# Corner products of a banded attention as stacked bf16 parts, and the five programs written out group by group

### Which function is being tuned?

```python
idx = jnp.clip(pos[None, :] - pos[:, None], -MAX_REL, MAX_REL) + MAX_REL
rk2 = rel_k[idx]
rv2 = rel_v[idx]
attn1 = jnp.einsum('bhqd,bhkd->bhqk', q, k)
attn2 = jnp.einsum('bhqd,qkd->bhqk', q, rk2)
attn = jax.nn.softmax((attn1 + attn2) / scale, axis=-1)
w1 = jnp.einsum('bhqk,bhkd->bhqd', attn, v)
w2 = jnp.einsum('bhqk,qkd->bhqd', attn, rv2)
x = (w1 + w2).transpose(0, 2, 1, 3).reshape(B, S, E)
out = x @ Wo.T + bo
```

### What was edited?

The corners are loaded three times, one under the other, on 96 partitions, with the left and the right corners in two slots. VectorE transposes them in blocks of 32, and GpSimd splits them into three bf16 parts (first part, rest, rest of the rest), one for each 32 partitions. A constant of ones and zeros on 96 partitions, the weights of the new products, adds the three parts and puts them in their 32 rows of a full 128-row result. The loops of all five engines become Python loops, so every group is written out and the counts that engines wait for are constants.

```diff
-        side = sb("side", [P, 2, HG * TPC, HP], F32)
+        side = sb("side", [HP * PARTS, 2, HG * TPC, HP], F32)
+        corner = sb("corner", [HP * PARTS, 2, HG * TPC, HP], F32)
+        cparts = sb("cparts", [HP * PARTS, 2, 2, HG * TPC, HP], BF16)
+        pick = sb("pick", [HP * PARTS, 2, P], BF16)
...
+                if last or qc:
+                    hold(s_corner, val(go, QC, qc))
+                for j in range(PARTS):
+                    sp.dma_start(side[HP * j:HP * j + HP, 0, :, :],
+                                 bass.AP(edge.tensor, edge.offset, [[SIDE, HP], [P * SIDE, HG * TPC], [1, HP]])).then_inc(s_side, 16)
+                    sp.dma_start(side[HP * j:HP * j + HP, 1, :, :],
+                                 bass.AP(skew.tensor, o + (P - HP) * PITCH + P, [[PITCH, HP], [SPAN, HG * TPC], [1, HP]])
+                                 ).then_inc(s_side, 16)
...
-                    pe.wait_ge(s_side[qc % 2], val(go, 16 * QC, 32 * (qc // 2 + 1)))
+                    pe.wait_ge(s_split, val(go, 4 * QC, 4 * (qc + 1)))
...
-                for h in (2 * pair, 2 * pair + 1):
-                    for qt, rows, place, pick in ((kt + 1, P - HP, 0, 0), (kt - 1, 0, P - HP, P - HP)):
-                        if TPC * qc <= qt < TPC * (qc + 1):
-                            place += P * qt - CH * qc
-                            mm = pe.matmul(st[rows:rows + HP, h, place:place + HP], side[:, qc % 2, TPC * h + qt - TPC * qc, :],
-                                           ident[:, pick:pick + HP], start=False, stop=True, skip_group_check=True,
-                                           tile_position=(0, rows))
+                for edge, qt in enumerate((kt + 1, kt - 1)):
+                    if TPC * qc <= qt < TPC * (qc + 1):
+                        place = P * qt - CH * qc + edge * (P - HP)
+                        for h in (2 * pair, 2 * pair + 1):
+                            mm = pe.matmul(st[:, h, place:place + HP], pick[:, edge, :],
+                                           cparts[:, qc % 2, edge, TPC * h + qt - TPC * qc, :],
+                                           start=False, stop=True, skip_group_check=True)
...
-            with pe.Fori(0, B * NG - 1) as g:
-                chunk((g, 0), 1, PLAN_C1)
-                chunk((g, 0), 2, PLAN_C2)
-                chunk((g, 0), 3, PLAN_A)
-                chunk((g, 1), 0, PLAN_B)
+            for g in range(B * NG - 1):
+                chunk((0, g), 1, PLAN_C1)
+                chunk((0, g), 2, PLAN_C2)
+                chunk((0, g), 3, PLAN_A)
+                chunk((0, g + 1), 0, PLAN_B)
...
+            def split_corners(go, qc):
+
+                done = [val(go, 4 * QC, 4 * qc + i + 1) for i in range(4)]
+                parts = cparts[:, qc % 2, :, :, :]
+                pool.wait_ge(s_corner, val(go, QC, qc + 1))
+                pool.sem_inc(s_seen, 1)
+                pool.tensor_copy(parts, corner[:, :, :, :]).then_inc(s_split, 1)
...
+                pool.tensor_tensor(corner[0:2 * HP, :, :, :], corner[0:2 * HP, :, :, :], parts[0:2 * HP], ALU.subtract
+                                   ).then_inc(s_split, 1)
...
+                pool.tensor_copy(parts[0:2 * HP], corner[0:2 * HP, :, :, :]).then_inc(s_split, 1)
...
+                pool.tensor_tensor(parts[rows], corner[rows, :, :, :], parts[rows], ALU.subtract).then_inc(s_split, 1)
...
+                    if i == 11 and following:
+                        split_corners(*following)
...
+            def turn_corners(go, qc):
+
+                dve.wait_ge(s_side, val(go, SIDES * QC, SIDES * (qc + 1)))
+                wait(dve, s_split, val(go, 4 * QC, 4 * qc))
+                dve.transpose(corner[:, :, :, :].rearrange("p e x q -> p (e x q)"),
+                              side[:, :, :, :].rearrange("p e x k -> p (e x k)")).then_inc(s_corner, 1)
...
                     if job == NEXT[qc]:
+                        turn_corners(go, qc)
                         dve.wait_ge(s_near[qc % 2], val(go, 16 * QC, 32 * (qc // 2 + 1)))
```

More of the change, by code:

```diff
@@ L480, in attention @@
         s_near = [sem(f"near_loaded{i}") for i in range(2)]
-        s_side = [sem(f"side_loaded{i}") for i in range(2)]
+        s_side, s_corner, s_split, s_pick = sem("side_loaded"), sem("corner_turned"), sem("corner_split"), sem("pick_ready")
+        SIDES = 16 * 2 * PARTS
         s_wrote = [sem(f"rows_written{i}") for i in range(2)]
@@ L700, in store @@
             def store(go):
-                sp.wait_ge(s_taken, val(go, NJ, NJ + (AT_B + JB.index(JWT[-1]) + 1 if go[1] == 0 else AT_A + len(JWT))))
+                sp.wait_ge(s_taken, val(go, NJ, NJ + (AT_B + JB.index(JWT[-1]) + 1 if sum(go) < B * NG - 1 else AT_A + len(JWT))))
                 dst = (t["att"][go[1]] if isinstance(go[0], int) else
@@ L715, in _ @@
             send_rows(0)
[L716 to L728, removed]
+            for g in range(B * NG - 1):
+                rows((0, g), 1)
+                load_near((0, g), 2, ((0, g), 1))
+                load_q((0, g + 1), 0, 1, s_q)
+                rows((0, g), 2)
+                load_near((0, g), 3, ((0, g), 2))
+                load_ahead((0, g + 1), (0, g))
+                rows((0, g), 3)
+                load_first((0, g + 1), (0, g))
+                rows((0, g + 1), 0)
+                load_near((0, g + 1), 1, ((0, g), 4))
+                load_rest((0, g + 1), (0, g))
+                store((0, g))
             last = (0, B * NG - 1)
@@ L763, in run_job @@
                     ahead = go
-                    if job == r0[0] and not isinstance(go[0], int):
+                    if job == r0[0] and sum(go) < B * NG - 1:
                         loaded, ahead = s_q, (go[0], go[1] + 1)
@@ L866, in chunk @@
                     prev = lambda: values(*((go, n - 1) if n else ((go[0], go[1] - 1), STEPS - 1)))
-                    if n == 0 and isinstance(go[0], int):
+                    if n == 0 and sum(go) == 0:
                         prev = lambda: None
@@ L888, in _ @@
                 run_job((0, 0), job, NR0 + i)
-            pe.wait_ge(s_ones, 7)
+            pe.wait_ge(s_ones, 5)
+            pe.wait_ge(s_pick, 1 + 2 * PARTS)
             chunk((0, 0), 0, PLAN_B0)
-            with pe.Fori(0, B * NG - 1) as g:
-                chunk((g, 0), 1, PLAN_C1)
-                chunk((g, 0), 2, PLAN_C2)
-                chunk((g, 0), 3, PLAN_A)
-                chunk((g, 1), 0, PLAN_B)
+            for g in range(B * NG - 1):
+                chunk((0, g), 1, PLAN_C1)
+                chunk((0, g), 2, PLAN_C2)
+                chunk((0, g), 3, PLAN_A)
+                chunk((0, g + 1), 0, PLAN_B)
             last = (0, B * NG - 1)
@@ L963, in _ @@
                     pool.sem_inc(s_seen, 1)
-            for i, first in enumerate((HP, 2 * HP)):
-                pool.memset(side[first:first + HP, :, :, :], 0.0).then_inc(s_ones, 1)
-                pool.wait_ge(s_ones, 6 + i)
-                pool.sem_inc(s_seen, 1)
-            pool.sem_inc(s_pw, 1)
+            pool.memset(pick[:, :, :], 0.0).then_inc(s_pick, 1)
+            pool.wait_ge(s_pick, 1)
+            pool.sem_inc(s_seen, 1)
+            for j in range(PARTS):
+                for edge, place in ((0, P - HP), (1, 0)):
+                    rows = slice(HP * j, HP * j + HP)
+                    pool.tensor_copy(pick[rows, edge, place:place + HP], t["identb"][rows, rows]).then_inc(s_pick, 1)
+                    pool.wait_ge(s_pick, 2 * j + edge + 2)
+                    pool.sem_inc(s_seen, 1)
+            pool.sem_inc(s_pw, 1)
+            def split_corners(go, qc):
+                done = [val(go, 4 * QC, 4 * qc + i + 1) for i in range(4)]
+                parts = cparts[:, qc % 2, :, :, :]
+                pool.wait_ge(s_corner, val(go, QC, qc + 1))
+                pool.sem_inc(s_seen, 1)
+                pool.tensor_copy(parts, corner[:, :, :, :]).then_inc(s_split, 1)
+                pool.wait_ge(s_split, done[0])
+                pool.sem_inc(s_seen, 1)
+                pool.tensor_tensor(corner[0:2 * HP, :, :, :], corner[0:2 * HP, :, :, :], parts[0:2 * HP], ALU.subtract
+                                   ).then_inc(s_split, 1)
+                pool.wait_ge(s_split, done[1])
+                pool.sem_inc(s_seen, 1)
+                pool.tensor_copy(parts[0:2 * HP], corner[0:2 * HP, :, :, :]).then_inc(s_split, 1)
+                pool.wait_ge(s_split, done[2])
+                pool.sem_inc(s_seen, 1)
+                rows = slice(HP, 2 * HP)
+                pool.tensor_tensor(parts[rows], corner[rows, :, :, :], parts[rows], ALU.subtract).then_inc(s_split, 1)
+                pool.wait_ge(s_split, done[3])
+                pool.sem_inc(s_seen, 1)
             def take_off(go, qc):
@@ L989, in band, with chunk @@
                     pool.sem_inc(s_seen, 1)
-            def chunk(go, qc):
+            def chunk(go, qc, following):
                 take_off(go, qc)
@@ L995, in chunk @@
                         band(go, QT * qc + i)
```

(18 more changed lines are left out.)

### What did one profiled run look like?

How to read it: one execution, slowest core, us unless ns; L and a number is a source line. 1 busy time by engine, 2 the same in 40 slices (tenths; PEclk the granted TensorE clock), 3 DMA queues, 4 the chain that set the end, 5 groups by cost and what they waited for, 6 DMA issues and landing times. The chain is left out here.

```text
span 2778.7 us, 55011 instructions
## 1 busy us (share of the span) xinstructions
PE 2477.2 (89%) x17240; PEld 1152.2 (41%) x17240; DVE 1797.3 (65%) x4873; ACT 1319.8 (47%) x1541; POOL 486.4 (18%) x892
## 2 busy tenths in 40 slices
PE   4838999999999999999999999899999669989998
PEld 2412333433433343343334334333433346656666
DVE  3848887877777777777877777887786142432123
ACT  2512655455456545555654555565456422342222
POOL 1550211111122112111211121112122120001000
PEclk8966999999999999999999999999999879999999
DMA  4883223333422342442233234333321240001000
GB/s 159 273 235 88 59 63 79 79 79 85 85 64 66 77 81 52 99 91 68 65 81 78 53 69 106 78 69 76 82 51 44 50 132 16 8 23 61 8 8 16
DMA packets 391606, 212.23 MB, mean 76 GB/s; under 512 B 179319, under 2 KB 380539, under 8 KB 391291
## 3 DMA queue, kind: packets, MB, share of 16 engines
q1 hardware_dynamic: 299930, 167.31, 25.4%
q10 hardware_dynamic: 91360, 41.05, 5.6%
HBM read 124.83 MB, written 83.02 MB: 75 GB/s over the span
## 5 line engine op out<-in xcount | busy, mean ns | idle before, releaser
L1034 DVE TENSOR_REDUCE mx<-sc_ps 128x1 f32<-128x512 f32 (+5 forms) x2368 | 1260.1, 570 | 397.1 <-PE sc_ps L810 380.9
L937 ACT ACTIVATE pr<-st_ps 128x1024 f32<-128x1024 f32 x1024 | 1003.7, 1022 | 801.8 <-PE st_ps L830 453.6
L810 PE MATMUL sc_ps<-ks,qs 96*128 96x512 bf16 (+3 forms) x2432 | 718.8, 361 | 58.7 <-DVE on L1069 17.1
L830 PE MATMUL st_ps<-qs,ks 99*128 99x512 bf16 (+3 forms) x2304 | 621.3, 350 | 26.4 <-issue 18.2
L856 PE MATMUL o_ps<-pr,vs 128*32 128x512 f32 (+4 forms) x5120 | 557.5, 525 | 0.4 <-ACT pr L937 0.4
L986 POOL COPY pw<-pr 32x128 f32<-32x128 f32 (+3 forms) x752 | 230.0, 306 | 1259.4 <-ACT pr L937 1163.9
L810 PEld LDWEIGHTS sc_ps<-ks,qs 96*128 96x128 bf16 x2432 | 195.6, 98 | 571.9 <-DVE mx L1034 222.3
L830 PEld LDWEIGHTS st_ps<-qs,ks 99*128 99x128 bf16 x2304 | 215.4, 100 | 222.3 <-ACT pr L937 69.4
L1423 PE MATMUL hp_ps<-x1t,w1s 128*128 128x512 f32 x512 | 231.0, 604 | 21.6 <-ACT hid L1499 17.5
L1499 ACT ACTIVATE hid<-hp_ps,b1s 128x512 f32<-128x512 f32 x128 | 86.1, 686 | 273.9 <-PE hp_ps L1423 273.7
L1437 PE MATMUL op_ps<-w2s,hid 128*128 128x256 f32 x960 | 212.7, 383 | 0.0
(11 more groups left out here) (148 smaller groups left out, 1363.3 us busy)
## 6 DMA issues: line engine op xcount, KB each, us to landing
near<-skewed_rows SPq DMA_DIRECT2D x32, 1280.0 KB, 7.5
skewed_rows<-band_rows ACTq DMA_DIRECT2D x98, 220.5 KB, 2.8
skewed_rows<-band_rows ACTq DMA_DIRECT2D x117, 147.0 KB, 2.1
k_parts<-parts SPq DMA_DIRECT2D x64, 192.0 KB, 3.4
qs<-q_parts SPq DMA_DIRECT2D x192, 64.0 KB, 2.4
ks<-k_parts SPq DMA_DIRECT2D x144, 64.0 KB, 2.3
ks<-k_parts SPq DMA_DIRECT2D x48, 192.0 KB, 6.6
v_ones<-vst SPq DMA_DIRECT2D x64, 136.0 KB, 2.2
```

The source lines that it names most:

```text
L810: mm = pe.matmul(bank[:, a - lo:e - lo], qs[0:KR, qc, h, q0:q0 + P], ks[0:KR, kind, h, a:e], start=(i == 0), stop=True, skip_group_check=True)
L830: mm = pe.matmul(st[:, h, a - CH * qc:e - CH * qc], ks[:, kind, h, P * kt:P * kt + P], qs[:, qc, h, a - CH * qc:e - CH * qc], start=(i == ...
L937: act.activation(pr[:, n % PRB, 2 * pair:2 * pair + 2, :], st[:, 2 * pair:2 * pair + 2, :], ACT.Exp).then_inc(s_exp, 1)
L1034: ins = dve.tensor_reduce(mx[:, row, place:place + 1], bank[:, a:e], AX.X, ALU.max)
```

### What were the times without the change?

| what | value |
|---|---|
| median of three runs | 2780.17 us (2777.75 to 2781.43) |
| profiled execution | 2780.79 us, span 2778.7 us |
| busy over the span | PE 89%, DVE 65%, ACT 47%, POOL 18% |
| attention, 900 to 1300 us | PE 370.10, DVE 305.15, ACT 218.43, POOL 69.92 us of 400 |
| granted TensorE clock, 900 to 1300 us | 0.99 |

### What did the forecast say?

TensorE was taken to bound the kernel in attention, about 93% busy; 2780 - 45 (corners) - 12 (loops) + 15 (transposes) gave about 2738 us, 8 times in 10 between 2705 and 2772.

### Faster or slower?

Run time went up by 0.72%.

The kernel after takes 2798.72 us (median of four runs, 2793.76 to 2805.88) against 2779.1 us (four runs) for the kernel before in the same series: ratio 1.0072, 95% interval 1.0046 to 1.0098. It is about 20 us slower. The profiled execution took 2793.76 us, with a span of 2791.9 us.

What follows compares the result with a forecast made beforehand.

Steps and rivals of the forecast that it cites:

- The splits on GpSimd: GpSimd's splitting of the corners, some 6 us a chunk: claimed to have slack, with GpSimd idle most of the time.
- the sum: Whole kernel: 2780 - 45 - 12 + 15, about 2738 us.
- Writing out the loops: At the loops' ends, TensorE's six or seven idle spells, 14.8 us, would mostly go: 12 us saved.
- The corners of one step and pair of heads (a visit): Where corners are added, 352 visits: each falls from about 0.33 to 0.18-0.27 us, saving 20 to 55, say 45 us.
- The price of a short product: In a corner visit, each new short bf16 product costs 0.065 to 0.1 us, with 2.7 a visit on average.
- The added transposes on VectorE: One 96x1024 transpose in each of 32 chunks, about 1.35 us each, 43 us; more than half hidden, 15 us lost.
- The six corner transfers: Loads of the corners: claimed to have slack, lying well ahead of the chunk that uses them; no cost added.

### Why was the prediction wrong?

The prediction was 2738 us, faster; the kernel became slower, 2798.72 us against 2779.1. The main cause: GpSimd's new split instructions run just when VectorE, in a chain of short instructions at a chunk's end, splits the row maxima into bf16 parts, and hold up VectorE's casts there (the collision, below). TensorE waits for that chain and then works for some microseconds at half its clock. With the same instructions and the splits two steps earlier, the kernel took 2713.5 us, 85 us less; with the splits added alone, on data that nobody uses, to the kernel that had only its loops written out, it took 2812.5 us instead of 2734.6, 78 us more.

1. **The splits on GpSimd were put at no cost: they lay well ahead of the chunk that uses them, and GpSimd sat idle most of the time.** This is the step that failed. It is true of who waits for the splits: in the kernel after no wait of TensorE ends with them. But what they did to the engine beside them had no place in the sum. The two casts of the chain grew from 175 ns to 593 and 997 ns on average over the whole run, one to 2.05 us, ending with GpSimd's instruction (1047.20 and 1047.16). TensorE's wait there doubled, from 44.9 to 88.1 us. Reductions in the casts' place took 170 ns beside a split, so it is a matter of the instruction's form. The Trainium skill, in "SBUF — State Buffer", section "Who interferes with whom", says that VectorE and GpSimd share a pair of ports as an exclusive lock: copies and casts in a two-port mode contend with GpSimd, and the second to issue waits for the whole of the first; instructions with two inputs in SBUF contend with a GpSimd instruction that reads SBUF; reductions do not contend. The trace agrees: casts were held to the end of the split, reductions in their place took 170 ns beside it, and the subtractions with two inputs, 175 ns each before, were then held, 442 and 992 ns on average.

2. **The clock was not in the sum.** Behind the longer waits the granted clock fell: 0.59 in the six microseconds after a wait of 3.47 us, 1.00 after one of 0.73 us at the same place before. Behind all 14 waits of 3.46 us or more it was 0.57 to 0.72. With the splits two steps earlier the same 16280 products were busy 42.9 us less. So of the 80.6 us between those two profiled spans about half is idle time and half is work done more slowly. In the wait of 3.47 us the clock fell while TensorE stood idle, before the slow products began. How long a wait has to be for this was not tried, and behind waits of about 2.3 us the clock was lower in some places and full in others.

3. **Writing out the loops was to bring 12 us, most of the 14.8 us that TensorE stood idle at their ends.** Right in direction, too small in size: the loops written out alone brought 48 us (2782.4 to 2734.6). The idle spells themselves were as read, six loops' ends of 2.07 to 2.69 us; but five of the six were followed by work at a lower clock (1.88 us instead of 1.04 for four long products after 2.47 us of idleness). Of the 42.9 us between the two profiled spans 18.4 us is busy time for the same products, and 24.5 us idle time. About 10 us of the latter was not followed to its place, and how much of the 18.4 us lies behind the loops' ends was not separated.

4. **The corners of one step and pair of heads (a visit) were to cost 0.18 to 0.27 us instead of 0.33, which saves 45 us in all.** The price of a short product was put at 0.065 to 0.1 us and is 0.025: two take 0.05 us and four 0.10, so the term was mis-sized. From the long product before a visit to the next product it took 0.22 us instead of 0.50, an estimated 93 us over all visits. The Trainium skill, in "TensorEngine Tiling (Array Packing)", section "Key Properties", says that changing the tiling mode drains the array; this agrees with the 0.27 us for which the weight loads stood idle in each of 352 visits before. The 19 such spells after come without a change of mode: they lie behind long products at the lower clock, where a weight load shows 0.15 us instead of 0.10.

5. **The added transposes on VectorE were to lose 15 us.** Of the estimated 93 us at the visits only 21 reached the kernel's time even without the collision (2734.6 us with the loops alone, 2713.5 us with the splits two steps earlier). TensorE was busy 76.3 us less and idle 51.8 us more: the score products waited 99.5 us instead of 62.2, above all for VectorE's maxima. With the transposes left out that wait was 84.7 us and the time 2703.5 us, within the interval of the kernel with them. So they are at most a part, and 15 us is neither shown nor refuted. The six corner transfers did not have all the slack that they were given: VectorE's first transpose waited 5.7 us for them, in front of a single wait of TensorE of 6.6 us, and six waits for the keys' transfers, 5.5 us together, are new. The rest of what was given back is open.

By medians: loops -48, corners without the collision -21, the collision +85, together +16 (the difference measured in its own series: +20). Without the collision the kernel took 2713.5 us, inside the forecast range of 2705 to 2772 us; that is partly luck, as the loops brought 36 us more than was forecast and the corners with their transposes 9 us less.

### What carries over to other kernels?

Before work is given to an engine because it is idle, look at what the engine beside it does at that very time: on VectorE and GpSimd a short instruction on the critical chain can last as long as a long one of the neighbour, and a longer duration of an instruction whose size has not changed is how that is seen. Moving the same work by two steps was worth 85 us. A short wait of TensorE can also have a second price, the slower clock behind it (here 42.9 us of slower work beside 37.7 us of idle time), so durations of the same products are to be compared next to the idle times.

### What did the runs show of the hardware?

- A cast of 16 elements on VectorE took 0.17 us alone and up to 2.05 us beside a GpSimd subtraction; a reduction over the same elements took 0.17 us inside a GpSimd split, 23 times out of 23.
- VectorE's subtractions with two inputs in SBUF were held up as well, 992 ns on average for the last one instead of 175, once the casts ahead of them were not.
- Products of 32 columns with 128 columns of weights started 0.025 us apart (two in 0.05 us, four in 0.10), though each weight load shows 97 ns. The Trainium skill, in "TensorE: Matmul & The Clock Gate", section "Wait — 56ns, not 53.3ns?", gives about 25 ns as the least distance of two starts; the trace agrees.
- At six loops' ends TensorE stood idle for 2.07 to 2.69 us; in the six microseconds behind the granted clock was 0.50 at one (1545.69 us), 0.72 to 0.74 at four and 1.00 at one (808.77 us).
